# A two-layer decoder on one core: eighteen fp32 projections as three rounded products each, and three steps moved in the second layer

## The chip, the cores and the metric

The kernel runs on one core of one Trainium2 chip. The metric is the device time of one execution in microseconds (us). The core's engines work through instruction queues of their own and meet only at semaphores: TensorE (PE, whose weight loads are PEld), VectorE (DVE), ScalarE (ACT), GpSimd (POOL) and SyncE (SP), which here only issues the transfers.

## The reference

The reference is a decoder of two layers, post-normalised, on `x` of 4 x 256 tokens with 256 features, all in fp32. The part that the change's first half touches is the first attention, a linear attention:

```python
def _L0_attn_ref(x, cos, sin, Wq, Wk, Wv, Wo):
    ...
    q = _feature_map(proj(Wq))          # elu(y) + 1
    k = _feature_map(proj(Wk))
    v = proj(Wv)
    kv = jnp.einsum('bhtd,bhte->bhde', k, v)
    z = 1.0 / (jnp.einsum('bhtd,bhd->bht', q, k.sum(axis=2)) + 1e-06)
    out = jnp.einsum('bhtd,bhde,bht->bhte', q, kv, z)
    ...
x = _layernorm(x + _L0_attn_ref(...))                 # stage A
x = _layernorm(x + _L0_xattn_ref(ctx_512, x, ...))    # stage B, two graph attention layers
x = _layernorm(x + _L0_ffn_ref(...))                  # stage C, ternary weights
x = _layernorm(x + _L1_attn_ref(...))                 # stage D, causal attention, 16 heads
x = _layernorm(x + _L1_xattn_ref(x, ctx_512, ...))    # stage E, latent attention, 16 heads
x = _layernorm(x + _L1_ffn_ref(...))                  # eight experts, two chosen
```

In stage E the context rows `ctx_512` are first rotated (`kv_rope = kv_c * cos + rotate_half(kv_c) * sin`).

## The kernel before

The program is written out engine by engine; every order is the order of the Python calls in the function of that engine (`@block.tensor`, `@block.scalar`, `@block.vector`, `@block.gpsimd`), and every dependence is a semaphore wait in that order. Nothing is scheduled by a tool. The 1024 tokens are eight tiles of 128 (`TILES`), in two halves of four (`p` is the half, `tt` the tile in it). Results of TensorE go to eight banks (`bank0` to `bank7`); `claim(b, ...)` makes TensorE wait until the last reader of a bank is done.

Stage A on TensorE is `project_queries(0)`, `project_tile(0, 0..3)`, `project_queries(1)`, `key_values(0)`, then the four tiles of the second half between steps of the first half. A query bank takes two products (two chunks `c` of 128 input features), and so does a tile, whose bank holds keys and values: four fp32 products 128x512 in each call of `project_queries`, two in each of `project_tile`, 24 in all. The trace lists an fp32 product as two records, so eight records are four products; L397 is the queries' line and L406 the tiles'. ScalarE moves the values out (`move_values`, L985) and takes exponentials (`feature_exp`, L1008); VectorE makes `min(y, 0)` (`feature_min`, L1361) and `max(y, 0) + exp` (`feature_add`, L1367), and after the last of these the residual and the norm.

Rounded products stand elsewhere in this kernel already: a factor is rounded to fp32r by ScalarE (`hi`), VectorE takes the rest (`lo = whole - hi`), and TensorE adds `lo*hi + hi*lo + hi*hi` in one bank. The experts at the end work so (L921, products 128x512).

Stage D runs a loop over `k`, a pair of heads a step, 32 pairs (`DP * B`, `DP` = 8) and three to five steps more to drain it. In step `k` TensorE makes the scores of pair `k + 1` (L713), turns the probabilities of pair `k - 2` (L365) and mixes every second step (L737). The scores use a ring of three banks, so `scores(k + 1)` waits for VectorE's first row minimum of step `k` (L1630). VectorE's step is two row minima, a reciprocal (L1644), a copy (L1650, every fourth step also L1656), and at named steps something extra:

```python
                    if k == DP + 4:
                        context_rope()
                    if k == 3 * DP:
                        statistics(3, 0)
                    if k == 3 * DP + 1:
                        norm_scale(3, 0)
                    if k >= DP * B:
                        latent_step(k - DP * B)
```

`context_rope` is eight instructions in one piece (L1524, L1527 twice a pass, L1532); its result is wanted at step 25. `statistics(3, 0)` takes the statistics of four tiles (L1324, L1327); GpSimd's `inverse_std` (L1857, L1858) follows, then `norm_scale` (L1351).

From step 32 on the first steps of stage E run inside this loop: `latent_step` on each engine (TensorE scores L822 and queries `latent_queries` L806; VectorE row maxima L1682 and rests of the queries L1585; ScalarE exponentials L1206). ScalarE's step in that stretch is `latent_step(k - 33)`, then the roundings of the latent queries (`QUERY_STEPS`, L985 to `R`), then its copy of a turned probability tile (L985 to `E`, which releases the bank and later the mix).

Of the kernel before, what the change touches and what calls it, by code (L numbers as in the profile page):

```python
# [29 lines left out]
F32 = mybir.dt.float32  # L30
# [54 lines left out]
def build_decoder(nc, x, x_t, ctx_rows, ctx_t, wa, gat_w0, gat_w1, gat_a, gat_b, ffn1, ffn3, ffn2,  # L85
# [3 lines left out]
    with ctx:  # L89
# [114 lines left out]

        w_hi, w_lo = ([carve(RF, 3072 * i + 1536 * u, 3, 2, D) for u in range(2)] + [carve(ternary, 1536 * i, 3, 2, D)]
# [32 lines left out]

        q_ps, kv_ps, f_min, f_exp, f_done, v_done = (sem("a_" + n) for n in "q_ps kv_ps min exp feat v".split())
# [39 lines left out]
        def nd_bank(p, tt):  # L279

            return (4, 5, 6, 7)[tt] if p else 6 + tt % 2

# [65 lines left out]
        def _(pe):  # L348
# [41 lines left out]
            def project_queries(p):  # L390
                pe.wait_ge(ld[f"xt{p}"], 16)
                if p == 0:
                    pe.wait_ge(ld["wq"], 16)
                for oc in range(2):
                    ps = claim(oc, (f_done, 6 * p + oc + 1))
                    for c in range(2):
                        last = pe.matmul(ps[:], wa_q[:, c, oc * P:(oc + 1) * P], XT[:, c, p * PT:(p + 1) * PT],  # L397
                                         start=(c == 0), stop=(c == 1))
                    last.then_inc(q_ps, 1)

            def project_tile(p, tt):
                if p == 0 and tt == 0:
                    pe.wait_ge(ld["wkv"], 16)
                ps = claim(2 + tt, (f_done, 6 * p + tt + 3), (v_done, TPP * p + tt + 1))
                for c in range(2):
                    last = pe.matmul(ps[:], XT[:, c, (TPP * p + tt) * P:(TPP * p + tt + 1) * P], wa_kv[:, c, :],  # L406
                                     start=(c == 0), stop=(c == 1))
                last.then_inc(kv_ps, 1)
# [574 lines left out]
        def _(act):  # L983
# [42 lines left out]

            def stage_a():
                for i in range(6):
                    if i < TPP:
                        move_values(0, i)  # L1030
                    feature_exp(0, i)
# [115 lines left out]
            def stage_d():  # L1147
# [147 lines left out]
        def _(dve):  # L1295
# [72 lines left out]

            def stage_a():
                for k in range(7):  # L1370
                    if k < 6:
                        feature_min(0, k)
                    if k:
                        feature_add(0, k - 1)
# [143 lines left out]
            def context_rope():  # L1518
                dve.wait_ge(ld["ctxr"], 16)
                dve.wait_ge(ld["mrope"], 16)  # L1520
                kv, hf = KVR[:, :, 0, :], CTX // 2
                dve.wait_ge(y_ready, 3 * TILES)
                for s in range(2):
                    dve.tensor_tensor(kv_cos[:, s::2, :], kv[:, s::2, :],  # L1524
                                      mrope[:, 0, s, :].unsqueeze(1).broadcast_to([P, B, CTX]), ALU.mult)
                    for a in range(2):
                        last = dve.tensor_tensor(kv_sin[:, s::2, a * hf:(a + 1) * hf], kv[:, s::2, (1 - a) * hf:(2 - a) * hf],  # L1527
                                                 mrope[:, 1, s, a * hf:(a + 1) * hf].unsqueeze(1).broadcast_to([P, B, hf]),
                                                 ALU.mult)
                link(last)  # L1530
                for a in range(2):
                    last = dve.tensor_tensor(KVR[:, :, a, :], kv_cos[:, :, :], kv_sin[:, :, :], ALU.add)  # L1532
                last.then_inc(kvr_done, 1)
# [77 lines left out]
            def stage_d():  # L1611
# [7 lines left out]
                for k in range(DP * B + 5):  # L1619
# [456 lines left out]
```

## Time and profile before

| what | value |
|---|---|
| three runs | 658.74, 662.65 and 663.80 us, median 662.65 |
| the profiled execution | 661.11 us, of which the span of its instructions is 659.3 |
| busy share of the span | PE 93%, DVE 71%, ACT 59%, POOL 43% |
| chain that ended last | PE 69%, DVE 16%, ACT 7%, issue 6%, POOL 1% |
| granted TensorE clock | mean 0.979 of 2.4 GHz |

The chain follows the last instruction back through what released each step, so its shares say which engine's work is worth time where it stands. A share of busy time is only an average over stages.

### The profile page before, as it was taken

How to read it: one execution, taken by the hardware profiler on the slowest of the kernel's cores; microseconds unless marked ns; L12 is line 12 of the kernel's file. 1: busy time of each engine (PE TensorE's matmuls, PEld its weight loads, DVE VectorE, ACT ScalarE, POOL GpSimd, SP SyncE). 2: the span in 40 equal slices, each digit the busy share in tenths (PEclk: the TensorE clock that was granted, in tenths of full speed). 3: DMA queues.
4: the chain of work that ended last, by engine and by line, in shares of the span. 5: the costliest groups of instructions: out<-in, count | busy, mean ns of one | idle time of the engine just before them, and what ended most of it. 6: DMA issues, size and time to landing. Idle time of an engine off the chain costs nothing.

```text
span 659.3 us, 13678 instructions
## 1 busy us (share of the span) xinstructions
PE 612.7 (93%) x4556; PEld 488.1 (74%) x4556; DVE 469.4 (71%) x1476; ACT 386.7 (59%) x1160; POOL 284.2 (43%) x484
## 2 busy tenths in 40 slices
PE   9988879999979999989997889999999999999994
PEld 5676557878757667666676778887877888888883
DVE  2688998777967856868784687788686765555556
ACT  2487688979943548776875545655555654333221
POOL 2536676757722005544944744343463224222002
PEclk9999789999999999999999999999999999999997
DMA  8700004511040040000000000000001111000001
GB/s 246 255 1 2 1 1 94 166 32 66 1 161 1 0 177 16 2 2 2 1 2 1 1 2 2 1 1 1 2 1 50 48 49 49 2 0 1 1 1 64
DMA packets 7690, 24.84 MB, mean 38 GB/s; under 512 B 2141, under 2 KB 3101, under 8 KB 7005
## 3 DMA queue, kind: packets, MB, share of 16 engines
q1 hardware_dynamic: 7621, 23.97, 11.2%
q8 instruction: 37, 0.61, 0.4%
q14 instruction: 32, 0.26, 0.1%
HBM read 22.92 MB, written 1.05 MB: 36 GB/s over the span
## 4 chain that ended last, share of the span: by engine, by line
PE 69%; DVE 16%; ACT 7%; issue 6%; POOL 1%; DVEq 0%; POOLq 0%; ACTq 0%
PE bank L921 13%; PE bank L365 11%; PE bank L934 6%; PE bank L846 4%; PE bank L806 4%; PE bank L713 3%; PE bank L822 3%; PE bank L862 3%; DVE A L1454 3%; PE bank L362 2%; PE bank L406 2%; ACT A L1068 2%; ACT A L1206 2%; DVE A L1463 2%; PE bank L590 2%
## 5 line engine op out<-in xcount | busy, mean ns | idle before, releaser
L365 PE MATMUL bank<-ident,A 128*128 128x128 f32 x800 | 117.2, 280 | 14.4 <-POOL A L1906 8.3
L365 PEld LDWEIGHTS bank<-ident,A 128*128 128x128 f32 x800 | 91.5, 144 | 32.2 <-POOL A L1906 15.6
L1906 POOL TENSOR_SCALAR A<-A 128x256 f32<-128x256 f32 x128 | 83.2, 661 | 46.4 <-DVE A L1445 45.3
L1929 POOL TENSOR_SCALAR A<-A 128x256 f32<-128x256 f32 x128 | 59.3, 483 | 76.0 <-DVE A L1676 76.0
L1206 ACT ACTIVATE A<-bank,A 128x256 f32<-128x256 f32 x128 | 59.0, 473 | 56.1 <-DVE A L1682 56.1
L1929 POOL TENSOR_SCALAR A<-A,sum_d 128x128 f32<-128x128 f32 (+1 forms) x128 | 52.8, 434 | 54.4 <-DVE sum_d L1644 54.1
L921 PE MATMUL bank<-RF 128*128 128x512 f32 x288 | 67.7, 390 | 0.0
L1068 ACT ACTIVATE A<-A 128x256 f32<-128x256 f32 x128 | 63.5, 501 | 0.0
L921 PEld LDWEIGHTS bank<-RF 128*128 128x128 f32 x288 | 53.3, 188 | 10.6
L1258 ACT ACTIVATE A<-bank 128x512 f32<-128x512 f32 x32 | 19.0, 598 | 69.8 <-PE bank L921 69.8
L1187 ACT ACTIVATE A<-A,nmin_d 128x128 f32<-128x128 f32 (+1 forms) x128 | 56.4, 446 | 5.6 <-DVE nmin_d L1630 5.6
L1770 DVE TENSOR_TENSOR A<-A,bank 128x512 f32<-128x512 f32 x32 | 21.9, 687 | 53.0 <-ACT A L1258 28.0
L1056 ACT ACTIVATE A<-bank 128x512 f32<-128x512 f32 x64 | 37.8, 593 | 21.8 <-PE bank L514 18.8
L1454 DVE CUSTOM_DVE_ANT_0 A<-A 128x256 f32<-128x256 f32 x128 | 49.0, 419 | 0.0
L1682 DVE TENSOR_REDUCE A<-bank 128x2 f32<-128x512 f32 x64 | 42.6, 672 | 8.1 <-PE bank L822 8.0
L1630 DVE CUSTOM_DVE_ANT_0 A<-bank,tri 128x128 f32<-128x128 f32 (+1 forms) x128 | 38.6, 353 | 10.5 <-PE bank L713 9.1
L1937 POOL TENSOR_TENSOR RF<-MW,RF 128x1536 fp32r<-128x1536 f32 (+1 forms) x8 | 21.4, 2670 | 52.4 <-ACT RF L985 52.4
L1463 DVE COPY A<-bank 128x512 f32<-128x512 f32 x64 | 43.7, 684 | 0.1
L1857 POOL TENSOR_SCALAR veps<-mean_var 128x4 f32<-128x4 f32 (+1 forms) x13 | 4.1, 312 | 91.7 <-DVE mean_var L1327 61.8
L1689 DVE COPY A<-bank 128x512 f32<-128x512 f32 x64 | 41.0, 681 | 2.3 <-PE bank L365 2.3
L985 ACT ACTIVATE A<-bank 128x512 f32<-128x512 f32 (+3 forms) x58 | 25.9, 475 | 27.1 <-PE bank L406 17.3
L513 PE MATMUL bank<-R,RA 104*128 104x256 f32 x128 | 39.6, 331 | 0.2 <-ACT A L1056 0.2
(185 smaller groups left out, 1511.4 us busy)
## 6 DMA issues: line engine op xcount, KB each, us to landing
MW<-moe_dram SPq DMA_DIRECT2D x8, 768.0 KB, 4.3
MW<-ffn_dram SPq DMA_DIRECT2D x3, 768.0 KB, 16.4
MW<-m_q_dram SPq DMA_DIRECT2D x2, 1024.0 KB, 7.1
MW<-m_o_dram SPq DMA_DIRECT2D x1, 2048.0 KB, 9.7
MW<-m_kcq_dram SPq DMA_DIRECT2D x2, 768.0 KB, 6.6
XT<-x_t_dram SPq DMA_DIRECT2D x2, 512.0 KB, 5.3
X<-x_dram SPq DMA_DIRECT2D x1, 1024.0 KB, 13.6
WEa<-c_sel_dram SPq DMA_DIRECT2D x1, 832.0 KB
```

What stands on the lines that cost most here:

```text
L365: return pe.transpose(dst, src, ident[:])
L513: pe.matmul(to, sel_r[:, h, :], rows[:, j * S:(j + 1) * S], start=True, stop=False)
L921: last = pe.matmul(ps[:], w_[:, part, c, mc * P:(mc + 1) * P], x_[:, c, :], start=(i == 0), stop=(i == 5))
L1068: last = act.activation(pb[:, n % 4, s * S:(s + 1) * S], eb[:, n % 2, s * S:(s + 1) * S], ACT.Exp, bias=nmax_b[:, n % 4, s:s + 1], scale=-1.0,
L1187: last = act.activation(pd[:, n % 6, o:o + w], ns_d[:, n % 3, o:o + w], ACT.Exp, bias=nmin_d[:, n % 6, s:s + 1], scale=-1.0, accum_out=sum ...
L1206: last = act.activation(pe_[:, n % 6, s * S:(s + 1) * S], bank[n % 3][:, s * S:(s + 1) * S], ACT.Exp, bias=nmax_e[:, n % 6, s:s + 1], accu ...
L1454: last = dve.tensor_tensor_reduce(eb[:, n % 2, s * S:(s + 1) * S], nl[:, n % 2, s * S:(s + 1) * S], mask[lp % 2][:, 2 * j + s, :], 1.0, BI ...
L1463: dve.tensor_copy(ptb[n // 4 % 2][:, n % 4, :], bank[2 + n % 2][:]).then_inc(b_ev, 1)
L1682: dve.tensor_reduce(nmax_e[:, n % 6, :], bank[n % 3][:].rearrange("p (s n) -> p s n", s=2), AX.X, ALU.max, negate=True).then_inc(e_max, 1)
L1689: dve.tensor_copy((pte1 if n // 4 % 2 else pte0)[:, n % 4, :], bank[3 + n % 2][:]).then_inc(e_ev, 1)
L1906: last = pool.tensor_scalar(w, w, sum_b[:, n % 4, s:s + 1], 1.0, ALU.mult, ALU.mult)
L1929: last = pool.tensor_scalar(w, w, sums[:, n % ring, s:s + 1], 1.0, ALU.mult, ALU.mult)
```

## The change

First, all projections of stage A but the first six products (`project_queries(0)` and `project_tile(0, 0)`) become three rounded products each. Seven parts are split for it, in this order: two chunks of the first tokens (0, 1), two of the key and value weights (2, 3), the query weights (4), two chunks of the second tokens (5, 6). ScalarE rounds (`rounded`), VectorE subtracts (`split_rest`), each 128x512, between their steps of stage A. TensorE waits for `a_lo` 4 before the tile (0, 1) and for `a_lo` 7 before the second queries.

Second, in stage D `context_rope` is cut into four pieces at steps 12 to 15; the statistics of the third norm's first half are taken as two tiles at step 20 and two at step 24; and on ScalarE, from step 32 on, `latent_step` comes after the query roundings and the copy of the step instead of before them.

```diff
+        def projection_part(i):
+
+            if i in (0, 1, 5, 6):
+                p, c = i // 5, i % 5 if i < 2 else i - 5
+                return "xt1" if p else "xt0", XT[:, c, p * PT:(p + 1) * PT], in_hi[p][:, c, :], in_lo[p][:, c, :]
+            if i < 4:
+                return "wkv", wa_kv[:, i - 2, :], wkv_hi[:, i - 2, :], wkv_lo[:, i - 2, :]
+            return "wq", wa_q, wq_hi, wq_lo
...
             def project_queries(p):
-                pe.wait_ge(ld[f"xt{p}"], 16)
                 if p == 0:
+                    pe.wait_ge(ld["xt0"], 16)
                     pe.wait_ge(ld["wq"], 16)
+                    products = [(wa_q, XT, c) for c in range(2)]
+                else:
+                    pe.wait_ge(a_lo, 7)
+                    products = [(w_, x_, c) for c in range(2) for w_, x_ in
+                                ((wq_lo, in_hi[1]), (wq_hi, in_lo[1]), (wq_hi, in_hi[1]))]
...
             def project_tile(p, tt):
                 if p == 0 and tt == 0:
                     pe.wait_ge(ld["wkv"], 16)
+                    products = [(XT, wa_kv, c) for c in range(2)]
+                else:
+                    if p == 0 and tt == 1:
+                        pe.wait_ge(a_lo, 4)
+                    products = [(x_, w_, c) for c in range(2) for x_, w_ in
+                                ((in_lo[p], wkv_hi), (in_hi[p], wkv_lo), (in_hi[p], wkv_hi))]
...
+            def rounded(i):
+                what, whole, hi, _ = projection_part(i)
+                act.wait_ge(ld[what], 16)
+                copy(hi, whole).then_inc(a_hi, 1)
...
+            def split_rest(i):
+                _, whole, hi, lo = projection_part(i)
+                dve.wait_ge(a_hi, i + 1)
+                dve.tensor_tensor(lo, whole, hi.bitcast(F32), ALU.subtract).then_inc(a_lo, 1)
...
-                    if k >= DP * B:
-                        latent_step(k - DP * B - 1)
                     if k == 3 * DP + 2:
                         turn_context()
...
                         copy(ptd[:, n % 8, :], bank[3 + n % 2][:, 0:384]).then_inc(d_eva, 1)
+                    if k >= DP * B:
+                        latent_step(k - DP * B - 1)
...
-                    if k == DP + 4:
-                        context_rope()
-                    if k == 3 * DP:
-                        statistics(3, 0)
+                    if DP + 4 <= k < DP + 8:
+                        context_rope(k - DP - 4)
+                    if k in (2 * DP + 4, 3 * DP):
+                        row_statistics(3, 0, k // (3 * DP))
```

VectorE at the start of the program, before (minima and sums of the features; `bank` is TensorE's output, `A` the features and their scratch):

```order
L1361 TENSOR_SCALAR A<-bank 128x512 x2
L1367 SCALAR_TENSOR_TENSOR A<-bank,A 128x512
L1361 TENSOR_SCALAR A<-bank 128x256
L1367 SCALAR_TENSOR_TENSOR A<-bank,A 128x512
L1361 TENSOR_SCALAR A<-bank 128x256
L1367 SCALAR_TENSOR_TENSOR A<-bank,A 128x256
```

The same place in the changed kernel (`XT` is the transposed input, `WA` the weights, `R` and `RF` hold the parts):

```order
L1409 TENSOR_TENSOR R<-XT,R 128x512 x2
L1398 TENSOR_SCALAR A<-bank 128x512
L1409 TENSOR_TENSOR RF<-WA,RF 128x512 x2
L1398 TENSOR_SCALAR A<-bank 128x512
L1404 SCALAR_TENSOR_TENSOR A<-bank,A 128x512
L1409 TENSOR_TENSOR RF<-WA,RF 128x512
L1398 TENSOR_SCALAR A<-bank 128x256
L1409 TENSOR_TENSOR RF<-XT,RF 128x512
L1404 SCALAR_TENSOR_TENSOR A<-bank,A 128x512
L1409 TENSOR_TENSOR RF<-XT,RF 128x512
L1398 TENSOR_SCALAR A<-bank 128x256
```

Seven subtractions stand between the first four minima now.

ScalarE at the end of stage D, before, from the roundings of latent queries 4 and 5 on (`R<-bank` are roundings of latent queries, `E<-bank` the copies of turned tiles, `A<-bank,A` four exponentials of stage E):

```order
L985 ACTIVATE R<-bank 128x256 x2
L985 ACTIVATE E<-bank 128x384
L1206 ACTIVATE A<-bank,A 128x256 x4
L985 ACTIVATE R<-bank 128x256 x2
L985 ACTIVATE E<-bank 128x384
L1206 ACTIVATE A<-bank,A 128x256 x4
L985 ACTIVATE R<-bank 128x256
L985 ACTIVATE E<-bank 128x384
```

The same place in the changed kernel:

```order
L1009 ACTIVATE R<-bank 128x256 x2
L1009 ACTIVATE E<-bank 128x384
L1009 ACTIVATE R<-bank 128x256 x2
L1009 ACTIVATE E<-bank 128x384
L1243 ACTIVATE A<-bank,A 128x256 x4
L1009 ACTIVATE E<-bank 128x384
L1243 ACTIVATE A<-bank,A 128x256 x4
L1009 ACTIVATE R<-bank 128x256
```

The roundings of queries 6 and 7 and two copies now stand ahead of the exponentials that they followed.

## Rows read from the trace of the kernel before

**Rows 1.** Chain of waits, opening; start, length, engine, bank, line, records.
```profile
9.94 6.87 PE bank L406 x16
16.81 3.43 PE bank L397 x8
```

**Rows 2.** Chain of waits, experts, rounded products 128x512.
```profile
519.39 5.49 PE bank L921 x24
```

**Rows 3.** Groups by line and shape: busy us, mean ns, idle before.
```profile
L1782 DVE TENSOR_TENSOR RF<-XT,RF 128x512 fp32r<-128x512 f32 x4 | 2.7, 687 | 0.6 <-ACT XT L985 0.6
L985 ACT ACTIVATE RG<-A 128x512 fp32r<-128x512 f32 x32 | 20.1, 630 | 4.4 <-DVE A L1770 4.3
```

**Rows 4.** Timeline of VectorE, opening: start, length, instruction, [idle before].
```profile
8.26 0.69 DVE L1361 TENSOR_SCALAR A<-bank 128x512 f32<-128x512 f32 x1 [8.26 <-PE bank L397]
...
18.81 0.42 DVE L1367 SCALAR_TENSOR_TENSOR A<-bank,A 128x256 f32<-128x256 f32 x1 [0.15 <-ACT A L1008]
```

**Rows 5.** Issue of both projection weights (timeline), and landing after issue (tile WA).
```profile
1.45 1.05 SPq L290 DMA_DIRECT2D WA<-wa_dram  x2
...
DMA to landing us min/median/max: 4.2/5.8/11.7
```

**Rows 6.** Windows: stretch, its length, busy us of each engine, clock, DMA share.
```profile
28.00:30.00 2.00, 2.00 (x15) 1.74 (x14) 1.79 (x9) 1.18 (x3) 0.00 (x0) 1.00 0.29 60
```

**Rows 7.** Groups by line and shape, GpSimd and VectorE on two SBUF operands.
```profile
L1906 POOL TENSOR_SCALAR A<-A 128x256 f32<-128x256 f32 x128 | 83.2, 661 | 46.4 <-DVE A L1445 45.3
...
L1929 POOL TENSOR_SCALAR A<-A 128x256 f32<-128x256 f32 x128 | 59.3, 483 | 76.0 <-DVE A L1676 76.0
...
L1454 DVE CUSTOM_DVE_ANT_0 A<-A 128x256 f32<-128x256 f32 x128 | 49.0, 419 | 0.0
```

**Rows 8.** Timelines of TensorE and VectorE around the context's rotation, steps 12 and 13.
```profile
284.55 0.82 PE L365 MATMUL bank<-ident,A 128*128 128x128 f32 x6
287.34 0.92 PE L713 MATMUL bank<-A 16*128 16x128 f32 x8 [1.97 <-DVE nmin_d L1630]
...
283.46 0.51 DVE L1524 TENSOR_TENSOR Q<-KVR,mrope 128x256 f32<-128x256 f32 x1
...
285.35 1.29 DVE L1532 TENSOR_TENSOR KVR<-Q 128x512 f32<-128x512 f32 x2
286.56 0.28 DVE L1630 CUSTOM_DVE_ANT_0 A<-bank,tri 128x128 f32<-128x128 f32 x1
```

**Rows 9.** Timelines of VectorE, TensorE and GpSimd, steps 24 to 26.
```profile
325.83 1.39 DVE L1324 BATCH_NORM_STATS2 stat<-R 128x6 f32<-128x256 f32 x4
...
329.31 1.61 DVE L1351 TENSOR_SCALAR X<-R,mean_var,rstd 128x256 f32<-128x256 f32 x4
...
328.31 0.92 PE L713 MATMUL bank<-A 16*128 16x128 f32 x8 [1.53 <-DVE nmin_d L1630]
...
331.86 0.92 PE L713 MATMUL bank<-A 16*128 16x128 f32 x8
...
328.24 1.04 POOL L1858 TENSOR_TENSOR rstd<-veps,minus_half 128x4 f32<-128x4 f32 x1
```

**Rows 10.** Timelines at the end of stage D, TensorE, VectorE and ScalarE.
```profile
360.61 0.35 PE L806 MATMUL bank<-RF,WCr 128*128 128x256 f32 x1 [3.90 <-DVE RD L1585]
...
366.90 0.39 PE L822 MATMUL bank<-RF,RD 64*128 64x256 f32 x2
...
356.74 1.29 DVE L1682 TENSOR_REDUCE A<-bank 128x2 f32<-128x512 f32 x2 [2.36 <-PE bank L822]
359.71 0.75 DVE L1585 TENSOR_TENSOR RD<-bank,R 128x256 fp32r<-128x256 f32 x2 [1.68 <-ACT R L985]
...
359.28 0.67 ACT L985 ACTIVATE R<-bank 128x256 fp32r<-128x256 f32 x2
```

**Rows 11.** Windows with the granted clock (column before DMA share), start of stage E.
```profile
360.00:364.00 4.00, 3.39 (x22) 3.20 (x24) 1.00 (x4) 0.33 (x1) 0.94 (x2) 0.72 0.00 0
364.00:368.00 4.00, 3.89 (x46) 2.92 (x44) 1.35 (x3) 2.26 (x10) 2.04 (x4) 0.85 0.00 0
```

More of the change, by code:

```diff
@@ L403, in project_tile @@
                     pe.wait_ge(ld["wkv"], 16)
+                    products = [(XT, wa_kv, c) for c in range(2)]
[4 more added lines that the diff above has]
+                                ((in_lo[p], wkv_hi), (in_hi[p], wkv_lo), (in_hi[p], wkv_hi))]
                 ps = claim(2 + tt, (f_done, 6 * p + tt + 3), (v_done, TPP * p + tt + 1))
-                for c in range(2):
-                    last = pe.matmul(ps[:], XT[:, c, (TPP * p + tt) * P:(TPP * p + tt + 1) * P], wa_kv[:, c, :],
-                                     start=(c == 0), stop=(c == 1))
+                for i, (x_, w_, c) in enumerate(products):
+                    last = pe.matmul(ps[:], x_[:, c, tt * P:(tt + 1) * P], w_[:, c, :],
+                                     start=(i == 0), stop=(i == len(products) - 1))
                 last.then_inc(kv_ps, 1)
@@ L1025, in linear_out @@
                     copy(at0[:, c, :], bank[4 + c][:]).then_inc(at_done, 1)
+            def rounded(i):
+                what, whole, hi, _ = projection_part(i)
+                act.wait_ge(ld[what], 16)
+                copy(hi, whole).then_inc(a_hi, 1)
             def stage_a():
-                for i in range(6):
-                    if i < TPP:
-                        move_values(0, i)
+                for i in range(4):
+                    rounded(i)
+                feature_exp(0, 0)
+                rounded(4)
+                feature_exp(0, 1)
+                move_values(0, 0)
+                rounded(5)
+                feature_exp(0, 2)
+                rounded(6)
+                for i in range(3, 6):
+                    move_values(0, i - 2)
                     feature_exp(0, i)
@@ L1516, in ternary_weights, with context_rope @@
                     last.then_inc(quant, 1)
-            def context_rope():
-                dve.wait_ge(ld["ctxr"], 16)
-                dve.wait_ge(ld["mrope"], 16)
+            def context_rope(piece):
                 kv, hf = KVR[:, :, 0, :], CTX // 2
-                dve.wait_ge(y_ready, 3 * TILES)
-                for s in range(2):
+                if piece == 0:
+                    dve.wait_ge(ld["ctxr"], 16)
+                    dve.wait_ge(ld["mrope"], 16)
+                    dve.wait_ge(y_ready, 3 * TILES)
+                if piece < 2:
+                    s = piece
                     dve.tensor_tensor(kv_cos[:, s::2, :], kv[:, s::2, :],
@@ L1526, in context_rope @@
                     for a in range(2):
-                        last = dve.tensor_tensor(kv_sin[:, s::2, a * hf:(a + 1) * hf], kv[:, s::2, (1 - a) * hf:(2 - a) * hf],
+                        last = dve.tensor_tensor(kv_sin[:, s::2, a * hf:(a + 1) * hf],
+                                                 kv[:, s::2, (1 - a) * hf:(2 - a) * hf],
                                                  mrope[:, 1, s, a * hf:(a + 1) * hf].unsqueeze(1).broadcast_to([P, B, hf]),
                                                  ALU.mult)
[L1530 to L1533, printed above, removed]
+                    if piece == 1:
+                        link(last)
+                    return
+                last = dve.tensor_tensor(KVR[:, :, piece - 2, :], kv_cos[:, :, :], kv_sin[:, :, :], ALU.add)
+                if piece == 3:
+                    last.then_inc(kvr_done, 1)
             def x_rest(p, banks=(6, 7)):
```

27 lines of the change are left out of this document (21 added, 6 removed).

## The prediction

> **What bounds the kernel now.** I read the chain of waits first, because it says whose work sets the end in each stretch. In the opening it is TensorE's alone: its pieces follow each other without a gap from the first queries to about 38 us, and the projections are its largest ones [rows 1]. There every microsecond taken from TensorE's work counts, as long as nobody else becomes late. Then I read the timelines of the places that the other edits touch, in stage D, for idle time before a TensorE instruction and for who ended it: VectorE, three times, by 1.97, 1.53 and 3.90 us [rows 8 to 10]. Last, the windows, for the clock [rows 11]. The experts at the end are TensorE's alone and take over every earlier gain unchanged, as they start when the data is there.
>
> **The opening.** Four fp32 products 128x512 take 3.43 us [rows 1], 0.858 each. Twenty-four rounded ones of that size take 5.49 us among the experts [rows 2], 0.229 each, so three take 0.686. Eighteen are replaced (six in tiles 1 to 3, four queries, eight in the second half): 18 x (0.858 - 0.686) = 3.1 us less, all on TensorE's path.
>
> The parts cost 7 x 0.63 us on ScalarE and 7 x 0.69 on VectorE, by the nearest rows [rows 3]; before the first minimum VectorE is idle for 8.26 us [rows 4]. I walk the waits with these lengths. The first queries, four products that end at 9.94 [rows 1], need the first tokens, which are therefore there by 9.94 - 3.43 = 6.5. Parts 0 and 1 are rounded by 7.8 and subtracted by 8.5 at the latest. The key and value weights are the second issue of a pair that starts at 1.45 and ends at 2.50, and a landing takes about 5.8 us [rows 5]: 7.8. Their two chunks are rounded by 9.1. VectorE then has the first minimum in front of it (0.69 us) and subtracts until 10.6. TensorE wants part 3 when the first tile ends, half of a 3.43 us piece after 9.94, at 11.66: 1.1 us to spare, no wait. For parts 4 to 6 VectorE goes through minimum, sum, part 4, minimum, part 5, sum, part 6, and reaches the end of part 6 at about 14.6. TensorE wants it after three tiles of 6 x 0.229, at 15.8: 1.2 us to spare. The tightest wait comes next: `key_values(0)` needs the sum of the last tile. Before, that sum ends at 19.23 [rows 4] and the step can start at 20.24. Now the last tile ends at 15.8, and moving its values, minimum, exponential and sum put the sum at about 18.1; the queries end at 18.5. So 0.4 us remain where 1.0 did. Nothing late is shown by the loads either, whose traffic has all but ended by 30 us [rows 6], while the steps that need the last ones move from about 32 to 29. I take 3.1 us. The bounds are 3.2, with the shorter handling of the products' ends, and 0.7, if half of VectorE's time for the parts (7 x 0.69 / 2 = 2.4) came onto the path.
>
> Against this stands a rule. Parts 4 to 6 run beside GpSimd, which makes its first weights then. What the trace has of this meeting are the graph attention's steps: VectorE's operation on two SBUF operands takes 0.419 us there and has no idle time before it, while GpSimd's product of 128x256 takes 0.661 us where it takes 0.483 in stage E beside VectorE's reads of banks [rows 7]. So GpSimd pays, and it has time here. The Trainium skill (SBUF — State Buffer, Who interferes with whom) says that a VectorE instruction with two SBUF inputs and a GpSimd instruction that reads SBUF exclude each other, and that the one that starts second waits for the other's end. By that rule VectorE could be the one that pays, which is a rival below.
>
> **The rotation in four pieces.** TensorE ended step 12 at 285.30 (its turn begins at 284.55, six transposes) and started again at 287.34, after 1.97 us of idle time that the row minimum at 286.56 ended; VectorE's rotation lies before it, from 283.46 [rows 8]. Its eight instructions take 3.10 us: 1.89 for the products, 0.95 in each of two pieces, and 1.21 for the sums, 0.6 in each. With 0.95 us the minimum of step 13 starts at 284.5 instead of 286.56 and is done at about 285.15, before TensorE is ready. The second piece, behind the copy of step 13, ends near 287.3, and the minimum of step 14 at 288.0, where TensorE arrives at 288.4; the third ends near 289.8, its minimum at 290.5 against 290.7; the fourth lies before a residual that waits for TensorE anyway. So the idle time goes, and what is late next is TensorE itself: 2.0 us, at least 1.0 if the pieces at steps 14 and 15 (margins 0.4 and 0.2) let half of it return.
>
> **The statistics.** At step 24 four statistics take 1.39 us and TensorE idles 1.53 us behind them [rows 9]. Two fewer make this about 0.75 us shorter. But the norm's scaling at 329.31 begins when GpSimd's inverse deviation ends at 329.28, and that instruction's row shows no idle time before it: GpSimd comes from other work, and its time doesn't move. Scaling holds up the minimum that releases TensorE's scores at 331.86. Now TensorE comes 0.75 us sooner and waits until about 331.55: 0.3 us are left of the 0.75. The two statistics moved to step 20 stand in front of a minimum that had to wait for TensorE anyway, so I give them nothing; if they cost their full second half, 0.5 us, this edit is worth minus 0.2. Bounds 0.75 and minus 0.2, taken 0.3, as GpSimd's row is the firm one.
>
> **The tail of stage D.** TensorE idles 3.90 us before 360.61, for the rests of queries 6 and 7, which VectorE makes from 359.71 on, after ScalarE's roundings at 359.28 [rows 10]. These were possible at 356.7 at the latest, when TensorE stopped (360.61 - 3.90), but stood behind four exponentials that waited for VectorE's maxima. Moved ahead, they are done before VectorE needs them: it takes the rests right after its maxima, at 358.03 (356.74 + 1.29), ends 0.75 us later, and TensorE starts 0.15 us behind that as before, at 358.9: 1.7 us sooner. Then the copy that now precedes the next exponentials has to wait for TensorE's turn of the last pair, which starts after the next scores. That turn takes 0.8 us [rows 8]. Before, the exponentials followed the first of the maxima at once; now they start some 0.7 us later than they could, and the scores that stood at 366.90 [rows 10] wait about 0.6 for them. Net 1.1 us. The clock adds to it: after the 3.90 us without work it is granted at 0.72 and 0.85 over the two stretches of 4 us that follow [rows 11], which is 4 x 0.28 + 4 x 0.15 = 1.7 us lost to the lower level. The idle time falls to 2.2 us. The 1.97 us before 287.34 cost no clock, as the scores behind them take 0.92 us like those at 331.86 [rows 8, 9]; the 3.90 did; and 2.2 is nearer to the former. So 1.1 to 2.8 us, and I take 2.2.
>
> On that clock the Trainium skill (TensorE: Matmul & The Clock Gate, What's actually happening) says that the monitor's windows run free and are not tied to the kernel's start. By this one and the same idle time may cost in one execution and not in another, and this term would be 1.1 us in some and 2.8 in others; no run here shows the phase, and the middle that I take stands without it.
>
> **The sum.** 3.1 + 2.0 + 0.3 + 2.2 = 7.6 us. The profiled execution's 661.11 (659.3 of span and 1.8 around it) would become 653.5. It stands 1.5 below the median of the runs, 662.65, and near the mean of all four times, 661.6. From that mean I predict 654.0.
>
> **The rivals.**
> - *Half is given back in stage D* (0.20): the later pieces of the rotation return 1.0 us, and the tail keeps its lower clock. 3.1 + 1.0 + 0.3 + 1.1 = 5.5, so 656.1. For it: margins of 0.2 and 0.4 us. Against it: VectorE's waits for TensorE in those steps.
> - *VectorE comes late in the opening* (0.10): each of parts 4 to 6 waits for a GpSimd instruction of 0.66 us [rows 7], 2.0 us together. Of the 0.4 us before `key_values(0)` nothing remains and TensorE waits 1.6; the opening brings 1.5. Sum 6.0, so 655.6. Against it: in the same rows VectorE doesn't wait. This is the result of the rule on SBUF.
> - *The opening's gain isn't carried* (0.14): what follows at 38 us is a chain of four engines, and one that doesn't move, GpSimd's weights for the graphs for instance, could hold it. Then 4.5, so 657.1. For it: the pattern of the statistics, where a moved step meets a fixed one. Against it: all that follows is released by events of the opening.
> - *Slower* (0.04): the parts come so late that TensorE stands for over 2 us before the second tile, and the clock falls for the opening as it did after 3.90 us. The products after it would take 0.457 instead of 0.229: 54 x 0.229 = 12.3 us, the opening is slower by 9, and with 4.5 elsewhere the time is 666. It decides from an idle time above 2 us; I find none.
> - The forecast itself has 0.52, with a range of its own from 652 to 656.
>
> **How the numbers follow.** About 1% (6.6 us, 656.0) is what a measurement of this kernel can tell from no change. Faster by more: nine tenths of the forecast's 0.52, half of the first two rivals' 0.30, 0.62 in all. Within 1%: 0.34. Slower by more: 0.04. The range goes from 650.5 (all upper bounds, 3.2 + 2.0 + 0.75 + 2.8 = 8.75 from 661.6 give 652.8, less 2 for the spread of the runs) to 659.5 (657.1 and the same spread).
>
> **What would show it.** In the opening: TensorE without idle time from 5.8 to 35, the tiles' line at 0.229 us a product, and no wait for a subtraction. In stage D: no idle time of 1 us or more at steps 12 to 15; the scaling after step 24 still starting with GpSimd's end; TensorE idle for 2.2 us instead of 3.9 where stage E begins, and the full clock granted behind that. It would be wrong if TensorE waited for a part, or if the second half's values waited for a VectorE that lags.

## The result, and the profile after

The changed kernel takes 651.84 us (median of 4 runs, 650.78 to 654.04), the kernel before 663.22 beside it (4 runs): ratio 0.9845, 95% interval 0.98 to 0.9889. With the experiments came six more runs of the changed kernel and 57 of the kernel before. The mean of all ten of the changed kernel is 651.9, that of the 57 is 660.6 (657.7 to 664.3), 8.7 us apart; the first four runs of the kernel before lay high. The forecast was 654.0, 7.6 us less than 661.6. The profiled execution of the changed kernel takes 654.04 (span 652.3), 7.07 less than that of the kernel before.

The chain of waits in the opening of the changed kernel (start, length, engine, line) answers to [rows 1]:

```profile
10.15 5.81 PE bank L430 x22
15.96 2.72 PE bank L415 x12
18.68 1.85 PE bank L442 x16
...
21.92 0.50 issue
22.42 0.43 DVE A L1398
...
26.37 0.73 PE bank L451 x4
...
32.72 1.03 PE bank L524 x2
```

The twelve products of the second queries now take 2.72 us, 0.227 each, where four took 3.43. Until 21.9 the chain is TensorE's, as before. Then it goes through VectorE's and ScalarE's feature steps and the divisions to 26.37: this is new. There TensorE's weight load (PEld) waits for a division (L1470):

```profile
26.37 0.53 PEld L451 LDWEIGHTS bank<-A 128*128 128x128 f32 x4 [0.37 <-DVE A L1470]
```

VectorE's timeline (L1409 makes the second parts, L1404 a sum) shows that the parts themselves came in time:

```profile
5.12 1.29 DVE L1409 TENSOR_TENSOR R<-XT,R 128x512 fp32r<-128x512 f32 x2 [5.12 <-ACT R L1009]
9.08 1.28 DVE L1409 TENSOR_TENSOR RF<-WA,RF 128x512 fp32r<-128x512 f32 x2
...
14.05 0.72 DVE L1409 TENSOR_TENSOR RF<-XT,RF 128x512 fp32r<-128x512 f32 x1
...
18.06 0.43 DVE L1404 SCALAR_TENSOR_TENSOR A<-bank,A 128x256 f32<-128x256 f32 x1 [0.15 <-ACT A L1032]
```

Parts 0 to 3 are done at 10.36 and part 6 at 14.77, before TensorE wants them (11.3 and 15.8); the last tile's sum ends at 18.49, just as the queries do.

TensorE's scores and VectorE's rotation pieces, steps 12 to 15, answer to [rows 8]; GpSimd, VectorE and TensorE around step 25 to [rows 9]:

```profile
283.39 0.92 PE L737 MATMUL bank<-A 16*128 16x128 f32 x8
...
286.50 0.92 PE L737 MATMUL bank<-A 16*128 16x128 f32 x8
286.92 0.68 DVE L1589 TENSOR_TENSOR KVR<-Q 128x512 f32<-128x512 f32 x1
...
289.16 0.68 DVE L1589 TENSOR_TENSOR KVR<-Q 128x512 f32<-128x512 f32 x1
...
324.28 1.04 POOL L1916 TENSOR_TENSOR rstd<-veps,minus_half 128x4 f32<-128x4 f32 x1
...
325.36 1.60 DVE L1388 TENSOR_SCALAR X<-R,mean_var,rstd 128x256 f32<-128x256 f32 x4 [0.83 <-POOL rstd L1916]
...
327.65 0.92 PE L737 MATMUL bank<-A 16*128 16x128 f32 x8 [0.46 <-DVE nmin_d L1688]
```

At step 13 no idle time stands before the scores any more, and none of 1 us comes up at the later pieces. The scaling still begins with GpSimd's end (324.28 + 1.04 = 325.32). TensorE's timeline at the end of stage D answers to [rows 10], the windows to [rows 11]:

```profile
354.60 0.35 PE L830 MATMUL bank<-RF,WCr 128*128 128x256 f32 x1 [2.13 <-DVE RD L1643]
...
355.39 2.14 PE L375 MATMUL bank<-ones 128*128 128x128 f32 x10
357.46 0.58 PE L846 MATMUL bank<-RF,RD 64*128 64x256 f32 x2
...
361.76 0.39 PE L846 MATMUL bank<-RF,RD 64*128 64x256 f32 x2 [0.79 <-ACT A L1243]
```

```profile
352.00:356.00 4.00, 1.87 (x18) 1.69 (x17) 2.49 (x6) 2.02 (x9) 1.93 (x3) 0.95 0.00 0
356.00:360.00 4.00, 4.00 (x28) 3.49 (x26) 0.86 (x3) 0.00 (x0) 0.02 (x2) 0.62 0.00 0
```

The wait is 2.13 us instead of 3.90, the third scores now wait 0.79 for the exponentials behind the copy, and in this execution the clock fell here all the same.

The starts of equal instructions in the two traces give the lead of the changed kernel along the way: 2.46 us at the graphs' features (35.12 to 32.66), 1.91 at stage D's scores before the rotation (276.22 to 274.31), 3.95 behind the rotation (287.34 to 283.39), 4.21 behind the statistics (331.86 to 327.65), 5.14 at the third scores of stage E (366.90 to 361.76), 7.07 at the end. The last 1.9 come between 459 and 475 us, where the kernel before has a fall of the clock (0.59 from 460 to 464) and the changed one has none.

### The profile page after: what moved, and what is told of

Its sections match the earlier page's. It is cut to its first block, busy times and chain, and to the rows that moved or that the text cites. A ratio compares the mean times of both kernels' runs of the same rounds, so it can differ in the third digit from the quotient of the medians.

```text
span 652.3 us, 13728 instructions
## 1 busy us (share of the span) xinstructions
PE 608.3 (93%) x4574; PEld 491.3 (75%) x4574; DVE 473.5 (73%) x1483; ACT 390.6 (60%) x1167; POOL 285.1 (44%) x484
## 3 DMA queue, kind: packets, MB, share of 16 engines
q1 hardware_dynamic: 7621, 23.97, 11.3%
## 4 chain that ended last, share of the span: by engine, by line
PE 66%; DVE 16%; issue 7%; ACT 6%; POOL 4%; DVEq 0%; POOLq 0%; ACTq 0%
PE bank L945 13%; PE bank L378 10%; PE bank L958 6%; PE bank L870 4%; PE bank L830 4%; PE bank L846 3%; PE bank L886 3%; DVE A L1507 3%; PE bank L737 3%; PE bank L375 2%; DVE A L1516 2%; ACT A L1105 2%; PE bank L614 2%; PE bank L559 2%; DVE X L1388 2%
## 5 line engine op out<-in xcount | busy, mean ns | idle before, releaser
L1828 DVE TENSOR_TENSOR A<-A,bank 128x512 f32<-128x512 f32 x32 | 21.9, 688 | 53.0 <-ACT A L1295 28.0
L958 PEld LDWEIGHTS bank<-RF,RG 128*128 128x128 f32 x288 | 36.0, 192 | 0.9
```

The source lines that it names most:

```text
L958: last = pe.matmul(ps[:, (tt % 2) * D:(tt % 2 + 1) * D], g_[:, (2 * u + mc) % 4, tt * P:(tt + 1) * P], w_[:, 2, mc, :], start=(i == 0), st ...
```

## The experiments

The main theory after the result was that each edit is worth its own term; the main rival that one of them, or the clock, holds the larger part of the 11.4 us between the first medians. Each run shows the following in its profile: the first product of the graphs' features by tile, of stage D's scores, of stage E's scores and of the experts, the span, and how much of the full clock was lost (4 us times 1 minus the granted clock, summed over windows of 4 us) before 112 us, in stage D, and in stage E. From 640 us on every profile loses 2.1 to 4.6 us more, which the table leaves out.

| kernel | features | D | E | experts | span | lost |
|---|---|---|---|---|---|---|
| before | 36.1 | 244.0 | 355.7 | 512.6 | 659.3 | 6.8, 0, 3.4 |
| changed | 33.6 | 242.1 | 351.5 | 505.5 | 652.3 | 6.8, 0, 1.7 |
| a2_changed | 33.0 | 240.1 | 350.7 | 503.3 | 650.0 | 5.1, 1.7, 0 |
| e1_opening | 33.3 | 239.8 | 356.3 | 511.4 | 658.2 | 3.4, 5.1, 1.7 |
| e2_stage_d | 36.4 | 243.8 | 353.3 | 506.2 | 652.9 | 5.1, 0, 0 |
| e3_tail | 36.3 | 243.8 | 360.3 | 513.1 | 659.9 | 5.1, 5.1, 0 |
| e4_rotation | 35.6 | 243.2 | 354.6 | 510.7 | 657.4 | 5.1, 1.7, 3.4 |
| e10_opening_rotation | 33.2 | 239.7 | 351.0 | 508.5 | 655.3 | 3.4, 1.7, 5.1 |
| e9_dummies | 36.2 | 243.6 | 358.5 | 516.3 | 663.0 | 5.1, 3.4, 5.1 |
| e6_gap_filled | 33.0 | 239.8 | 349.2 | 500.7 | 647.4 | 5.1, 0, 0 |
| e7_no_filling | 33.8 | 240.9 | 351.5 | 504.5 | 651.3 | 5.1, 1.7, 1.7 |
| e11_graph_filled | 33.1 | 240.0 | 349.4 | 500.8 | 647.6 | 0, 0, 0 |
| e8_copy_later | 32.8 | 240.2 | 350.8 | 502.6 | 649.4 | 5.1, 1.7, 0 |
| e13_parts_only | 38.5 | 245.6 | 355.1 | 509.2 | 655.9 | 5.1, 0, 1.7 |

**The opening alone.** Stage D as before:

```
-   if DP + 4 <= k < DP + 8: context_rope(k - DP - 4)
+   if k == DP + 4: context_rope()          # and statistics, latent_step as before
```

> The kernel before with the opening's edits alone (parts, rounded products); stage D as before. Main theory: each edit is worth its own term, whatever the others do. Then TensorE comes to the first key products 1.6 us earlier and to the graphs' first features 2.5 us earlier than in the kernel before, as in the changed kernel, and the time is 2.5 us lower, 660.7 beside 663.2. Rival: the opening is worth more than its products, because with the work behind it moved the clock falls less in the graph attention (0.83 on average from 64 to 104 us in both profiles so far); then the time is 656 to 658, and the granted clock there is above 0.86. Second rival: the gain is lost before 274 us; then the first scores' step near 274 us starts less than 1 us earlier and the time is 662 or more.

Median 660.45 (12 runs) beside 659.31, ratio 1.002 [0.9999, 1.0041]: nothing in the whole. The lead is there at the features (2.8 us) and 4.2 at stage D, where the graph attention's clock lost 3.4 instead of 6.8. It goes in stage D, at the rotation. TensorE's timeline there, and then two of the windows:

```profile
283.13 1.53 PE L737 MATMUL bank<-A 16*128 16x128 f32 x8 [1.98 <-DVE nmin_d L1683]
```

```profile
284.00:288.00 4.00, 4.00 (x24) 2.82 (x24) 1.92 (x11) 2.03 (x8) 2.99 (x8) 0.50 0.00 0
288.00:292.00 4.00, 4.00 (x28) 2.77 (x21) 1.29 (x9) 2.17 (x9) 0.16 (x1) 0.50 0.00 0
```

Behind the same wait of 2 us as in [rows 8] the scores take 1.53 us instead of 0.92, at 1.2 GHz, and stage D takes 116.5 us from its first scores to stage E's instead of 111.7. So the main theory fails for the whole time, though not for the term, and neither rival fits: the gain went at a place that neither named. (The first rival's clock came true, 0.915 from 64 to 104 us; its time did not.) The other runs have no trace, but each lists its mean clock. Among those that list 0.980 the opening alone has a mean of 659.9 us (6 runs) and the kernel before one of 661.8 (14 runs): at an equal clock 1.9 us of the term are there in the whole time. Over all runs the clock is lower with the opening alone, 0.978 beside 0.981, and hides them.

**Stage D's three edits, the tail alone, the rotation alone.** The opening as before in each:

```
+   if DP + 4 <= k < DP + 8: context_rope(k - DP - 4)              # e2, e4
+   if k in (2 * DP + 4, 3 * DP): row_statistics(3, 0, k // (3 * DP))   # e2
+   latent_step(k - DP * B - 1)   # ScalarE, now behind the copy: e2, e3
```

> The kernel before with the three edits of stage D (rotation in four pieces, statistics in two halves, the order on ScalarE at the end), the opening as before. Main theory: rotation 2.0, statistics 0.3, end of the stage 0.9 as the changed kernel's trace shows them, 3.2 us together, 660.0 beside 663.2; nothing differs before 283 us. Rival: the larger part of the 11.4 us by which the medians differ comes from here; then 655 to 657.

> The kernel before with ScalarE's order at the end of stage D alone. Main theory: TensorE waits 2.1 us instead of 3.9 for the rests of queries 6 and 7, the third scores of stage E wait 0.8 us for the exponentials behind the copy, and from there the kernel is 0.9 us ahead: 662.3 beside 663.2. Rival from the prediction: with the shorter wait the clock does not fall, and 2.2 to 2.8 us remain; then no stretch of 4 us behind the wait has a granted clock below 0.9, and the time is 660.4 to 661.

> The kernel before with the rotation in four pieces alone. Main theory: TensorE's idle time of 2.0 us before the scores of step 13 goes, no other of 1 us or more comes up at steps 13 to 16, and 2.0 us remain to the end: 661.2 beside 663.2. Rival: the minima of steps 14 and 15, with margins of 0.4 and 0.2 us, return half of it: the scores of step 16 start only 1.0 us earlier and the time is 662.2.

Stage D's edits: 654.56, ratio 0.9927 [0.9901, 0.9953]. The tail alone: 658.85, ratio 0.9994 [0.997, 1.0018]. The rotation alone: 658.25, ratio 0.9967 [0.9939, 0.9994]. Together they bring more than the 3.2 us of the theory and more than apart: 654.1 in the mean beside 660.2 in the same series. At an equal clock the theory holds: 655.0 (the 3 runs that list 0.984 to 0.986) beside 658.3 (the 18 of the kernel before that list 0.985), 3.3 us. With one-piece rotation the tail alone meets the fall at 284 to 296 us too (5.1 lost, stage D again 116.5). Where the clock does not fall behind the tail's wait, the edit is worth more than 0.9; TensorE's timeline and one window of stage D's edits:

```profile
356.42 0.36 PE L806 MATMUL bank<-RF,WCr 128*128 128x256 f32 x1 [2.13 <-DVE RD L1590]
357.21 1.28 PE L362 MATMUL bank<-ones 128*128 128x128 f32 x10
...
362.05 0.39 PE L822 MATMUL bank<-RF,RD 64*128 64x256 f32 x2 [0.80 <-ACT A L1206]
```

```profile
356.00:360.00 4.00, 3.58 (x34) 3.35 (x35) 1.39 (x4) 0.98 (x5) 0.94 (x2) 1.00 0.00 0
```

From the first scores of stage E to the third it is 362.05 - 353.31 = 8.74 us here, 10.27 in the changed kernel's first profile, 11.17 in the kernel before: 0.9 for the order, 1.5 for the clock. All five profiles with ScalarE's old order have a fall behind the 3.90 us. Of the seven with the new order and the wait of 2.13 us two have one; in the other two the wait is filled.

**The changed kernel again, and products of ones in the place of the rotation's wait.**

```
+   if k == DP + 4:          # e9, in the kernel before, ahead of scores(k + 1)
+       keep_busy(8, 2)
```

> The changed kernel again, in as many runs as its parts had. Theory after the first four: the kernel before has two kinds of runs, some with the full clock behind TensorE's idle time at step 12 (about 287 us) and some in which the granted clock falls to 0.50 there for 10 us, which cost 4.7 us in the profiles of the opening alone and of the tail alone. The changed kernel doesn't stand there and has only runs of the first kind, so its gain is 2.5 + 2.0 + 0.3 + 0.9 = 5.7 us against the first kind and up to 5 more against the second: 652 to 654 beside a median of 659.3, its runs within 4 us. Rival: the opening gives nothing in the whole, as it gave nothing alone (660.45 beside 659.31); then the changed kernel equals the three edits of stage D, 654.6.

> The kernel before, with eight products of ones added before the scores of step 13, where TensorE waits 1.97 us for the row minimum behind the rotation; the rotation stays in one piece, so the wait stays. Theory: the wait itself costs 2 us in every run and the fall of the clock behind it 4 to 5 in some; with the products in the gap the fall is gone and the wait is not. Then no run is above 661.5, the profile shows a granted clock of 1.00 from 280 to 300 us, the scores of step 13 start no earlier than in the kernel before, and the median is 657.5 to 658.5 beside 659.3. Rival: the slower runs of the kernel before come from the graph attention's falls (64 to 100 us); then the highest runs stay at 663 to 664 and the median is within 0.5 of that of the kernel before.

The changed kernel: 651.43, ratio 0.9858 [0.983, 0.9885], below both forecasts. The kernel with the products: 660.35, ratio 0.9998 [0.9974, 1.0023], its runs from 658.1 to 664.8, as wide as those of the kernel before. They stand one turn ahead of the wait and take its place; TensorE's timeline and a window:

```profile
282.55 2.05 PE L362 MATMUL bank<-ones 128*128 128x128 f32 x16
284.53 0.92 PE L713 MATMUL bank<-A 16*128 16x128 f32 x8
...
327.89 1.52 PE L713 MATMUL bank<-A 16*128 16x128 f32 x8 [1.53 <-DVE nmin_d L1632]
```

```profile
328.00:332.00 4.00, 4.00 (x21) 3.35 (x22) 3.63 (x17) 2.84 (x10) 2.96 (x6) 0.51 0.00 0
```

The clock stays at 1.00 through the rotation, and the falls come behind the next waits instead: the statistics' (328 us), stage E's first (360), a later one (464). So the theory that a fall at 287 us makes the higher times of the kernel before fails: its runs are as wide without that wait. Taking one long wait away brought no clock back here, while others remained.

**Opening and rotation together.** The kernel before with these two edits; statistics and tail as before.

> The kernel before with the opening's edits and the rotation in four pieces; statistics and the order at the end of stage D as before. So far the opening alone gave nothing in the mean of 12 runs (660.6 beside 660.4) and the rotation alone 2.6. Theory: the opening's 2.5 us are there in every run, but alone its runs had a lower clock (mean 0.978 beside 0.982), since the wait of 2 us behind the rotation met the fall of the clock more often; with that wait gone both show: a mean of 655 to 656.5, 4 to 5 us under the kernel before, and no fall of the clock from 280 to 300 us. Rival: the opening's gain is taken back by the graph attention's falls whatever comes later; then 657.5 to 658.5, as with the rotation alone.

Median 656.25 (6 runs, mean 656.0) beside 661.43, ratio 0.9918 [0.9887, 0.9948]: 4.6 us below the mean of 660.6, where the two alone gave 0.0 and 2.8. No fall from 280 to 300; the profile has one behind the statistics' 1.53 us (0.57 from 324 to 328), one at stage E and a later one (456 to 464). The theory's figure holds, and the rival's does not. The mean clock is 0.981, that of the kernel before, and so the opening's term shows in the median too. Among the runs that list 0.980 the two alone nearly add up: opening 1.9 and rotation 3.0 (658.8, 5 runs) under 661.8, together 5.5 (656.3, 2 runs). That the rotation's wait lowered the clock of the opening alone rests on one profile.

**The products of ones at stage E.** The change itself leaves them as they were. In the changed kernel:

```
+   keep_busy(9, 2)              # e6 only
    latent_queries(1, 0, 7)
-   keep_busy(5, 6)              # e6 and e7
...
    scores(k + 1)
```

> The changed kernel, with the five products of ones that stand between the latent queries and the second scores at the start of stage E taken away, and nine put in front of those queries, where TensorE waits 2.13 us for the rests. Theory: the five stood on the path, 2.14 us at the clock that had fallen behind the wait. Now the clock stays at 1.00 from 350 to 364 us, the second scores start right behind the queries' last product, and the kernel is 2 to 3 us ahead from the third scores on: 649.5 to 651 where the changed kernel has 652 to 654. Rival: the second scores' maxima and exponentials are not what the third scores wait for, but the copies before them; then the gain is below 0.7 us.

> The changed kernel without those five products of ones, and none in the gap. Theory: the second scores come 1.1 us earlier at the full clock and 2.1 at the lower; the clock still falls behind the wait of 2.13 us in some runs, and the products behind it run at the lower level. Gain 1 to 2 us over the changed kernel, 651 to 652.5, less than with the gap filled. Rival: the products of ones behind the gap were what brought the clock back; without them the lower level lasts 2 us longer and the time is that of the changed kernel or above it.

The gap filled: 649.14 (6 runs, 648.59 to 651.16), ratio 0.9823 [0.9799, 0.9847], the best of all. No products: 650.3, ratio 0.9844 [0.9821, 0.9868]. That is 2.3 and 1.1 us under the changed kernel's 651.43 of the same series, as the theories had it (2 to 3, 1 to 2). From the first to the third scores both take 7.6 us where the changed kernel takes 8.73 at the full clock: the five stood on the path. In the profile of the filled gap:

```profile
350.13 2.27 PE L375 MATMUL bank<-ones 128*128 128x128 f32 x18
...
356.83 0.39 PE L846 MATMUL bank<-RF,RD 64*128 64x256 f32 x2 [0.80 <-ACT A L1243]
```

The third scores still wait 0.80 for ScalarE. Both profiles keep the full clock here, so these two runs don't tell what the filling adds; the means (649.4 and 650.8) differ by 1.4 in its favour, with a mean clock of 0.988 and 0.984.

**The graph attention's waits filled, and the divisions of the opening in another order.** The filled-gap kernel with

```
+   if k in (10, 12, 13, 19, 23): keep_busy(4, 2 + (k - 3) % 2)   # ahead of gat_turn(k - 3)
-   feature_add(1, 3)
    divide_tokens(0, 1)
+   feature_add(1, 3)
```

> The kernel with the gap before stage E filled, and two edits more: four products of ones before each of the five turns in the graph attention where TensorE waits 0.6 to 1.5 us (turns 7, 9, 10, 16 and 20), and in the opening VectorE's second division of tokens ahead of the last sum of the third tile. Theory: the falls of the clock from 64 to 100 us, which take 5.1 us off the full clock in seven of ten profiles, come from these waits; filled, they shrink to 1.7 or less and the time goes from 649.2 to 646.5 to 648. The transposes behind the first divisions start 0.3 us earlier than at 26.4. Rival: in the graph attention GpSimd and VectorE set the pace and TensorE's clock costs nothing there; then the falls go and the time stays within 0.7 us of 649.2. Third way: the products of ones come onto the path, and the time is 650 or more.

651.32 (6 runs), ratio 0.985 [0.982, 0.988]: by the median the third way. The profiled run is the fastest, 649.36, and would fit the rival as well, so the profile can't decide between the two. Up to 640 us not one window of it is below the full clock, yet stage D begins at 240.0, where the filled-gap kernel has 239.8 with 5.1 lost. TensorE's timeline shows two things:

```profile
28.34 0.44 PE L378 MATMUL bank<-ident,A 128*128 128x128 f32 x2 [0.22 <-DVE A L1472]
...
60.46 1.16 PE L375 MATMUL bank<-ones 128*128 128x128 f32 x8 [1.01 <-DVE A L1518]
```

The products wait for VectorE's copy that frees their bank, and so come behind the gap, onto the path: the turn behind them starts at 61.46, 3.11 us behind the features' product at 58.35, where it is 2.20 (60.39 - 58.19) in the filled-gap kernel. And the divisions' order brings the numerators forward (wait of 0.29 us less at 25.6), but the transposes behind the last division then wait, and `attention_out` starts 3.24 us behind the first transposes where it did 3.23: VectorE sets this end of the opening in both orders.

**The copy's place, and the parts alone.** Two variants of the changed kernel, one run each:

```
    # e8, last step of stage D: latent_step(1) ahead of the copy of tile 63
    # e13: fp32 products from XT, wa_q, wa_kv; waits for a_lo kept
```

> The changed kernel, with the exponentials of stage E's second pair put back ahead of the copy of the last turned tile (only at the last step of stage D; the roundings stay ahead of the first pair's). Theory: the copy's place costs the 0.8 us by which TensorE waits before the third scores, and without it this wait is below 0.2 us; the third scores start 0.7 us nearer to the second ones than the 4.3 us of the changed kernel. Rival: the copy, now later, holds up the last product with the values; then the third scores wait as before or longer.

> The changed kernel with the parts made on ScalarE and VectorE and waited for as now, but all projections of the opening as fp32 products as before, so that only the cost of making the parts is left. Theory: it is hidden; the first key products start at 20.1 us and the graphs' first features at 35.1, as in the kernel before, within 0.2. Rival (VectorE held up by GpSimd, as the forecast's second rival had it): the first key products start at 21 us or later. GpSimd's first weight products take 0.95 us each instead of 0.70 in both.

One row of TensorE with the copy later, then TensorE, GpSimd (its first weight product) and VectorE (part 5) with the parts alone:

```profile
358.77 0.39 PE L846 MATMUL bank<-RF,RD 64*128 64x256 f32 x2
```

```profile
22.52 2.02 PE L440 MATMUL bank<-A 128*128 128x136 f32 x16
...
14.69 0.72 POOL L1932 TENSOR_TENSOR A<-wg,A 64x256 f32<-64x256 f32 x1 [13.23 <-DMA wg<-gat_w_dram]
15.07 0.89 DVE L1407 TENSOR_TENSOR RF<-XT,RF 128x512 fp32r<-128x512 f32 x1
```

The third scores come 2.90 us behind the second (358.77 - 355.87) instead of 3.63 in a2_changed, without a wait: 0.73 us for the copy's place, as the theory had it. From stage E's first scores to the experts it is 151.8 us, 152.6 in a2_changed, so nobody else became late in this one run. With the parts alone the whole opening begins late in this execution (first tile's products at 12.22 instead of 9.78 in [rows 1]'s trace), so the absolute starts miss what was expected. The parts don't explain that: in the eight other profiles with parts this start lies between 9.20 and 10.15, in the five without between 9.29 and 10.14. From there to the first key products it is 10.30 us in both, and 26.3 to the graphs' features by tile. The parts cost nothing on the path. GpSimd's two products take 0.72 and 1.17 us, not 0.95 each; the last section comes back to this.

## Why the prediction was right

- **Opening, 3.1 us.** Measured 2.46 and 2.8; counted from the first tile's products, which start at times that differ by execution (9.78 before, 9.99 and 9.67 after), 2.7 in both. The price of a rounded product (0.227 against 0.229) and all the margins of the first half held, including the tightest. The step that failed is the one after: "the queries end at 18.5" was where I stopped walking. VectorE, which divides tokens between the second half's feature steps, makes TensorE wait 0.37 us at 26.37. That is nearly the whole difference, and by it the sign "without idle time from 5.8 to 35" failed. The parts are hidden, so the rival with GpSimd falls, but not for the reason given against it: VectorE does wait for GpSimd, by 0.5 us at most and for one part in a run, and the margin of 1 us takes it.
- **Is the opening's gain carried?** By 1.91 of 2.46 in this pair. From the features to stage D the profiles take 206.5 us with 3.4 us of clock lost, 206.8 to 207.6 with 5.1, and 207.9 and 208.5 with 6.8, so that a fall seems to cost about half of what it takes there. The missing 0.55 us are not explained by it, as both kernels of this pair lost 6.8; where they went stays open. Among the profiles that lost 5.1 the gain is carried whole: from the first tile's products to stage D it is 233.7 to 233.9 us with the old opening (e2, e3, e4, e9) and 230.5 to 231.0 with the new one (a2_changed, e6, e7, e8), 3.0 less.
- **Rotation, 2.0 us.** Measured 2.04, and no later piece returned any. What failed is the sentence that the 1.97 us "cost no clock": true of that execution, and not of two others with the same wait, where 5.1 us of the clock went and 4.8 of time. Nor does an idle time of about 2 us decide, as the tail's term and the slow rival had it: three profiles (a2_changed, e7, e8) lose 1.7 us right behind a wait of 0.75 at step 24, as in these two rows of a2_changed (a timeline's and a window's). (Step 12 ended at 285.37 by its own row, 287.34 - 1.97, not at 285.30; nothing hangs on it.)

```profile
321.65 0.92 PE L737 MATMUL bank<-A 16*128 16x128 f32 x8 [0.75 <-DVE nmin_d L1688]
...
324.00:328.00 4.00, 4.00 (x36) 2.97 (x36) 2.89 (x14) 2.63 (x10) 3.04 (x8) 0.75 0.01 2
```

- **Statistics, 0.3 us.** Measured 0.26 in this pair, by the mechanism named; this edit has no run of its own.
- **Tail, 2.2 us.** The waits were 2.13 (2.2 foretold) and 0.79 (0.6). Net 0.9 where the clock falls, about 2.4 where it doesn't, which is five of seven profiles; 0.9 lies below the range of 1.1 to 2.8, and the middle of 2.2 is near the mean of the seven, 2.0. That it differs by execution is what the prediction said; no run shows the phase that it gave as the reason.
- **Sum and base.** At an equal clock the forecast was 6.5 (7.6 less 1.1 for the clock). The runs list their clock: the kernel before at 0.985 has a mean of 658.3 (18 runs), the changed kernel at 0.984 to 0.986 one of 652.2 (5 runs): 6.1. The other 2.6 of the 8.7 go with the clock, whose mean is 0.986 against 0.981; the kernel before itself has 663.4 at 0.977 (7 runs), 5.1 us more than at 0.985. So without the clock the sum was right within 0.4 us, and the clock's term was too small, 1.1 for 2.6: it is not the tail's alone, but goes with the shorter waits of stage D (stage D's edits alone: 0.987). That the whole came so near was partly luck: the opening brought less than was forecast and the clock more.

Left open: how often the kernel before has which fall. Only one of its executions has a trace, and the run with the rotation's wait replaced says that its higher times don't all come from one place. The falls themselves are read off, not explained: no run sets them.

## What to carry to other kernels

A wait that costs nothing more than itself in one trace may cost more than twice its length on top in the next, through the clock behind it (4.8 us behind one of 1.98); so take several profiles, or group the runs by the clock that they list, before calling an edit worthless or an addition to its neighbour. Walk the waits of a shortened engine to the end of the stage, not to the first tight place: the next engine became the limit eight microseconds later. Products that are there to hold the clock should not stand on the path: behind the wait five of them cost 1.1 us, and where they wait for a bank themselves they cost what they were meant to save. That they win time inside a wait, on a bank that is free before it, is not shown beyond the 1.4 us between two means.

## What was not expected of the hardware

- The falls of the clock are not tied to a place. The same kernel has runs at 0.975 to 0.985, two profiles of the changed one differ in where its falls are, and with one wait filled the profile has them behind three later ones. The Trainium skill (TensorE: Matmul & The Clock Gate, What's actually happening) says that the monitor's windows run free of the kernel's start; these runs fit that, but none shows the windows.
- Behind a wait of 2 us the granted clock was 0.91, 0.50, 0.50 and 0.81 over four stretches of 4 us, though TensorE was busy in all of the last three; behind other waits of 0.7 to 3.9 us in stage D and at its end the loss is 0, 1.7 or 3.4 us.
- A loss of 5.1 us of the full clock cost 4.8 us in stage D. In the graph attention the falls seem to cost about half, and where products of ones kept the clock whole, nothing was won (240.0 against 239.8), though those products stood on the path themselves.
- The mean of a row hid a wait. GpSimd's first two weight products (64x256) take 0.72 us each in the kernel before. In the changed one their mean is 0.95, but the first takes 0.74 and the second, which starts while VectorE subtracts part 6 (14.05 to 14.77), 1.19; in a2_changed both start inside a subtraction and take 1.22 and 1.23. It goes the other way too: in e7_no_filling part 5 starts inside GpSimd's product and takes 1.19 instead of 0.69 [rows 3]. The first two rows are the changed kernel's, the others e7_no_filling's:

```profile
13.47 0.74 POOL L1934 TENSOR_TENSOR A<-wg,A 64x256 f32<-64x256 f32 x1 [12.02 <-DMA wg<-gat_w_dram]
14.18 1.19 POOL L1934 TENSOR_TENSOR A<-wg,A 64x256 f32<-64x256 f32 x1
...
12.90 0.74 POOL L1933 TENSOR_TENSOR A<-wg,A 64x256 f32<-64x256 f32 x1 [11.45 <-DMA wg<-gat_w_dram]
13.01 1.19 DVE L1408 TENSOR_TENSOR RF<-XT,RF 128x512 fp32r<-128x512 f32 x1
```

Whichever starts second ends 0.55 to 0.6 us behind the other's end, nearly its own length. The Trainium skill (SBUF — State Buffer, Who interferes with whom) lets the one that starts second wait for the other's end; these rows agree. The 0.661 us of [rows 7] is such a mean as well, of products from 0.48 to 0.91, and so "GpSimd pays" holds only where GpSimd starts second.
